# Last group of a graph layer pair on one core: z in banks 2 and 3, x1's power ahead of q's sum, u by halves, q's transposes between batches, stores on two queues

**Profiler page.** How to read it: one execution, slowest core, us unless ns; L and a number is a source line. 1 busy time by engine, 2 the same in 40 slices (tenths; PEclk the granted TensorE clock), 3 DMA queues, 4 the chain that set the end, 5 groups by cost and what they waited for, 6 DMA issues and landing times. The chain is left out here.

```text
span 406.6 us, 8038 instructions
## 1 busy us (share of the span) xinstructions
PE 394.6 (97%) x2696; PEld 357.6 (88%) x2696; DVE 336.5 (83%) x1098; ACT 283.5 (70%) x499; POOL 218.0 (54%) x200
## 2 busy tenths in 40 slices
PE   7999999999999999999999999999999999999893
PEld 6889989999898999989899998989999898999681
DVE  3477898897979889798988979798897979887875
ACT  3549575868859586885958678595868859584672
POOL 1835456565555656555565655556565555644122
PEclk9999999999999999999999999999999999999999
DMA  8821407140441615044161513416160441411102
GB/s 258 307 74 42 167 3 207 54 171 37 96 165 54 206 54 184 24 110 151 54 206 55 164 44 93 168 54 206 54 183 25 97 164 54 155 54 27 52 1 104
DMA packets 19489, 44.50 MB, mean 109 GB/s; under 512 B 4340, under 2 KB 4468, under 8 KB 19444
## 3 DMA queue, kind: packets, MB, share of 16 engines
q1 hardware_dynamic: 19016, 43.20, 32.4%
q10 hardware_dynamic: 432, 0.79, 0.5%
HBM read 35.56 MB, written 8.42 MB: 108 GB/s over the span
## 5 line engine op out<-in xcount | busy, mean ns | idle before, releaser
L271 PE MATMUL ps<-w_hi,h_lo 128*128 128x258 f32 x256 | 74.0, 289 | 0.0
L271 PE MATMUL ps<-w_hi,h_hi 128*128 128x258 f32 x256 | 73.0, 285 | 0.0
L271 PE MATMUL ps<-w_lo,h_hi 128*128 128x258 f32 x256 | 72.3, 282 | 0.0
L999 POOL TENSOR_TENSOR q<-sq 128x512 f32<-128x512 f32 x31 | 43.2, 1395 | 41.2 <-ACT sq L520 41.2
L271 PE MATMUL ps<-zt_hi,w_lo 128*128 128x512 f32 x128 | 53.6, 419 | 0.0
L513 ACT ACTIVATE h<-ps,vec_cols 128x512 f32<-128x512 f32 x64 | 43.8, 685 | 13.1 <-PE ps L271 11.4
L988 POOL TENSOR_TENSOR u_lo<-u,u_hi 128x512 fp32r<-128x512 f32 x28 | 36.2, 1291 | 29.4 <-ACT u_hi L527 24.9
L271 PE MATMUL ps<-zt_hi,w_hi 128*128 128x512 f32 x128 | 50.7, 396 | 0.0
L271 PE MATMUL ps<-zt_lo,w_hi 128*128 128x512 f32 x128 | 50.5, 395 | 0.0
L543 ACT ACTIVATE x<-r,nmr,rstd 128x256 f32<-128x256 f32 x64 | 33.3, 591 | 23.2 <-DVE nmr L722 23.2
L271 PEld LDWEIGHTS ps<-w_lo,h_hi 128*128 128x128 f32 x256 | 48.8, 191 | 0.0
(11 more groups left out here) (132 smaller groups left out, 1110.9 us busy)
## 6 DMA issues: line engine op xcount, KB each, us to landing
xt_in<-in_xt SPq DMA_DIRECT2D x16, 512.0 KB, 7.5
x_in<-in_x SPq DMA_DIRECT2D x16, 512.0 KB, 7.1
out_x<-y SPq DMA_DIRECT2D x15, 512.0 KB, 2.6
at_in<-in_adj_t SPq DMA_DIRECT2D x16, 256.0 KB, 5.2
a_in<-in_adj SPq DMA_DIRECT2D x16, 256.0 KB, 5.4
mask_in<-in_nodemask SPq DMA_DIRECT2D x16, 256.0 KB, 6.0
dn_rows<-dn_dram SPq DMA_DIRECT2D x16, 256.0 KB, 4.7
f<-in_w_t SPq DMA_DIRECT2D x2, 512.0 KB, 9.1
```

Source lines behind the costliest of these rows:

```text
L271: mm = nc.tensor.matmul(o, w[a], m[b], start=first and j == 0, stop=last and j == 2)
L999: Q.tensor_tensor(q1[:, half, :], sq[:, 2 * half, :], sq[:, 2 * half + 1, :], ALU.add).then_inc(s["q1_ready"], 1)
```

**Starting point.**

- median of 3 runs: 407.97 us
- the profiled execution's own time: 408.4 us
- its span in the profile: 406.6 us
- PE (TensorE matmul) busy: 394.6 us, 97%
- DVE (VectorE) busy: 336.5 us, 83%
- ACT (ScalarE) busy: 283.5 us, 70%
- POOL (GpSimd) busy: 218.0 us, 54%
- granted TensorE clock, 0 to 399 us: 1.00 of full speed
- granted TensorE clock, last 7.2 us: 0.90

**Reference program.**

```python
# x: (64, 128, 256), adj: (64, 128, 128), nodemask: (64, 128)
q, k = split(x @ Wqk); v = x @ Wv
w = nodemask / sqrt(256) * einsum('bid,bid->bi', q, adj_times_k)
x1 = layernorm(x + softmax(w, axis=1)[:, :, None] * v)
def hypergraph_conv(x, adj, W, b):
    H = (adj != 0); w = adj[:, 0, :]
    Dn = inverse(H @ w); Be = inverse(H.sum(axis=1))
    return Dn * (H @ (Be * (H.T @ (x @ W.T)))) + b
h = relu(hypergraph_conv(x1, adj, W1, b1))         # 512 hidden features
y = hypergraph_conv(layer_norm(h, gamma, beta), adj, W2, b2)
out = layernorm(x1 + (y + x1))
```

**Modification.** Only the 15th step (`last_step`, or `late`/`early`) and the tail behind it change.

- z of group 15 is written to banks 2 and 3 instead of 4 and 5, and no longer waits for the ScalarE copies of u0 of group 14 (`u0_ready`).
- On GpSimd, the power that makes x1's scale goes ahead of q's sum in the 15th step, and the sum waits for `nmr1_ready`. On TensorE, q's transposes in this step come behind the fourth second-layer product instead of ahead of it.
- The hidden norm and u of group 14 are made in two halves, and GpSimd's power for them comes ahead of the power of group 13's last norm. Of the last norm's statistics of group 13, two of four graphs are taken in the 15th step as before; the other two, the aggregates, and the bias (`final_bias`, which waits for GpSimd's power) now stand behind zt_low of group 15 and ahead of base and f of group 14.
- ScalarE's last norm of group 13 comes behind the first hidden block of group 15 instead of ahead of it.
- `base_rows(end)` comes ahead of group 14's final statistics instead of behind q's sums. In `w2_last` q's transposes come between graphs 1 and 2 of the last batch instead of ahead of the batch.
- The statistics of the end are reordered: the second half's statistics come ahead of the first half's variance. The output of the last group leaves as one store of graphs 0 and 1, issued by ScalarE, and one store each for graphs 2 and 3, issued by SyncE; before, SyncE issued two stores of two graphs.

```diff
@@ -153,6 +153,7 @@
...
         ps_last_q = ps[:, 7, :].rearrange("p (g n) -> p g n", g=GR)
+        ps_last_zt = ps[:, 2:4, :]
         ps_end = ps[:, 4:6, :].rearrange("p a (b d) -> p (a b) d", d=D)
@@ -226,10 +227,9 @@
...
 
-            def store_half(g, ks, sem, count):
+            def store_one(g, k, sem, count):
                 sp.wait_ge(sem, count)
-                sp.dma_start(out[g.n, :, ks[0]:ks[-1] + 1, :], y[:, g.par, ks[0]:ks[-1] + 1]).then_inc(
-                    stored[g.par], 16)
+                sp.dma_start(out[g.n, :, k:k + 1, :], y[:, g.par, k:k + 1]).then_inc(stored[g.par], 16)
 
@@ -258,10 +258,10 @@
...
             store(Group(0, NG - 2))
-            store_half(Group(0, NG - 1), HALVES[0], s["y_ready"], (NG - 1) * GR + 2)
-            store_half(Group(0, NG - 1), HALVES[1], s["y2_ready"], 2)
+            store_one(Group(0, NG - 1), 2, s["y2_ready"], 1)
+            store_one(Group(0, NG - 1), 3, s["y2_ready"], 2)
             sp.wait_ge(stored[0], 16 * (NG // 2))
-            sp.wait_ge(stored[1], 16 * (NG // 2 + len(HALVES) - 1))
+            sp.wait_ge(stored[1], 16 * (NG // 2 + 2))
 
...
         def _(pe):
@@ -350,14 +350,15 @@
...
 
-            def z_product(g):
+            def z_product(g, o=ps_zt):
 
                 pe.wait_ge(s["gp_ready"], g.n + 1)
-                wait(pe, s["u0_ready"], g.n * GR)
+                if g.n < NG - 1:
+                    wait(pe, s["u0_ready"], g.n * GR)
                 for k in range(GR):
...
                     for c in range(DC):
-                        mm = nc.tensor.matmul(ps_zt[:, c, k * N:(k + 1) * N], x1[:, g.par, k, c * P:(c + 1) * P],
+                        mm = nc.tensor.matmul(o[:, c, k * N:(k + 1) * N], x1[:, g.par, k, c * P:(c + 1) * P],
                                               gp[:, g.par, k, :], start=True, stop=True)
@@ -399,11 +400,11 @@
...
                 for hc in range(HC):
-                    if hc == HC - 1:
-                        pe.wait_ge(s["h_ready"], g.n * HC + HC)
-                        q_transposes(g, ps_last_q)
                     pe.wait_ge(s["h_lo_ready"], g.n * HC + hc + 1)
                     for k in range(GR):
+                        if hc == HC - 1 and k == 2:
+                            pe.wait_ge(s["h_ready"], g.n * HC + HC)
+                            q_transposes(g, ps_last_q)
                         mm = split_product(ps[:, LAST_BANK[k], 0:W2N],
@@ -457,8 +458,11 @@
...
                     w2_product(g, k)
-                q_transposes(g, ps_q)
+                if not early:
+                    q_transposes(g, ps_q)
                 w2_product(g, 3)
+                if early:
+                    q_transposes(g, ps_q)
 
@@ -480,7 +484,7 @@
...
             end = Group(0, NG - 1)
-            z_product(end)
+            z_product(end, ps_last_zt)
             pe.wait_ge(s["r1_ready"], NG * GR)
@@ -502,10 +506,10 @@
...
 
-            def zt_high(g):
+            def zt_high(g, zt=ps_zt):
                 act.wait_ge(s["z_done"], g.n + 1)
                 for c in range(DC):
-                    nc.scalar.copy(zt_hi[:, c, :], ps_zt[:, c, :]).then_inc(s["zt_hi_ready"], 1)
+                    nc.scalar.copy(zt_hi[:, c, :], zt[:, c, :]).then_inc(s["zt_hi_ready"], 1)
 
             def hidden(g, hc):
@@ -536,10 +540,10 @@
...
 
-            def x1_apply(n):
+            def x1_apply(n, ks=ALL):
                 act.wait_ge(s["nmr1_ready"], n.n + 1)
                 wait(act, s["base_ready"], n.n - 1)
-                for k in range(GR):
+                for k in ks:
                     nc.scalar.activation(x1[:, n.par, k, :], r1[:, k, :], ACT.Identity, bias=nmr1[:, k:k + 1],
@@ -623,15 +627,18 @@
...
             end = Group(0, NG - 1)
-            zt_high(end)
-            final_norm(Group(0, NG - 3))
+            zt_high(end, ps_last_zt)
             for hc in range(HC):
...
                     squares(end, hc // 2)
+                if hc == 0:
+                    final_norm(Group(0, NG - 3))
             u_copy(end, ALL, LAST_BANK)
...
             final_norm(end, HALVES[0], ps_end)
+            act.wait_ge(s["y_ready"], (NG - 1) * GR + 2)
+            act.dma_start(out[end.n, :, 0:2, :], y[:, end.par, 0:2]).then_inc(stored[end.par], 16)
 
...
         def _(dve):
@@ -732,10 +739,10 @@
...
 
-            def zt_low(g):
+            def zt_low(g, zt=ps_zt):
                 for c in range(DC):
                     dve.wait_ge(s["zt_hi_ready"], g.n * DC + c + 1)
-                    V.tensor_tensor(zt_lo[:, c, :], ps_zt[:, c, :], zt_hi[:, c, :].bitcast(F32),
+                    V.tensor_tensor(zt_lo[:, c, :], zt[:, c, :], zt_hi[:, c, :].bitcast(F32),
                                     ALU.subtract).then_inc(s["zt_lo_ready"], 1)
...
             def hidden_low(g, hc):
@@ -804,14 +811,19 @@
...
 
-            def final_aggregate(g, ks=ALL):
-                part = slice(ks[0], ks[-1] + 1)
-                done = g.n * GR + ks[-1] + 1
-                dve.wait_ge(s["st2_ready"], done)
+            def final_aggregate(g):
+                final_means(g)
+                final_variances(g)
+
+            def final_means(g, ks=ALL):
+                dve.wait_ge(s["st2_ready"], g.n * GR + ks[-1] + 1)
                 for k in ks:
...
                 ins.then_inc(s["mv2_ready"], len(ks))
-                dve.wait_ge(s["mv2_ready"], done)
+
+            def final_variances(g, ks=ALL):
+                part = slice(ks[0], ks[-1] + 1)
+                dve.wait_ge(s["mv2_ready"], g.n * GR + ks[-1] + 1)
                 V.tensor_scalar(ve2[:, part], mv2[:, part, 1], EPS / 4.0, None, ALU.add).then_inc(
@@ -851,9 +863,10 @@
...
                 x1_bias(n)
-                final_stats(last)
-                final_aggregate(last)
+                final_stats(last, HALVES[0])
                 square_sums(g, ps_q)
+                for ks in HALVES:
+                    hidden_stats(g, ks)
 
             def step(g, n, m, last, read):
@@ -921,29 +934,34 @@
...
             end = Group(0, NG - 1)
-            hidden_stats(Group(0, NG - 2))
+            for ks in HALVES:
+                u_rows(Group(0, NG - 2), ks)
+            zt_low(end, ps_last_zt)
+            final_stats(Group(0, NG - 3), HALVES[1])
+            final_aggregate(Group(0, NG - 3))
             final_bias(Group(0, NG - 3))
-            u_rows(Group(0, NG - 2))
-            zt_low(end)
             base_rows(Group(0, NG - 2))
...
             hidden_low(end, 1)
+            base_rows(end)
             final_stats(Group(0, NG - 2))
...
             square_sums(end, ps_last_q)
-            base_rows(end)
             final_bias(Group(0, NG - 2))
...
                 u_rows(end, ks, Group(0, NG - 2))
-            for ks in HALVES:
-                final_stats_last(end, ks)
-                final_aggregate(end, ks)
+            final_stats_last(end, HALVES[0])
+            final_means(end, HALVES[0])
+            final_stats_last(end, HALVES[1])
+            final_variances(end, HALVES[0])
+            final_means(end, HALVES[1])
+            final_variances(end, HALVES[1])
             final_bias(end, HALVES[0])
@@ -1032,10 +1050,15 @@
...
                 square_pair(g, 1)
+                if late:
+                    x1_rstd(n)
+                    pool.wait_ge(s["nmr1_ready"], n.n + 1)
                 square_blocks(g)
-                x1_rstd(n)
                 if late:
-                    final_rstd(last)
+                    for ks in HALVES:
+                        hidden_rstd(g, ks)
+                else:
+                    x1_rstd(n)
                 if m:
@@ -1061,7 +1084,7 @@
...
             end = Group(0, NG - 1)
-            hidden_rstd(Group(0, NG - 2))
+            final_rstd(Group(0, NG - 3))
             pool.wait_ge(s["u_ready"], (NG - 1) * GR)
```

**Estimate beforehand.** The last group's chain of hand-overs between engines, with TensorE's unbroken stretch in its middle, sets the end; +1.7 - 0.5 - 0.35 - 0.2 = about +0.65 us on 407.97 us gives 408.6 us, range 407.1 to 409.7 us.

**Effect.** The edit cost 0.65% of the run time.

The changed kernel took 410.81 us (410.44 to 411.13, 6 runs) against 408.05 us before in the same session: ratio 1.0065, 95% interval 1.0055 to 1.0076, so 2.8 us slower. Its profiled execution took 410.85 us, with a span of 409.0 us against 406.6 us.

The account below looks back on a forecast made before the run.

Parts of the forecast that it names:

- the start of the tail gets earlier: Start of the last group's tail: u of group 14 ends at 381.5 us, first hidden block starts about 0.95 us earlier.
- f is late: Ahead of the third hidden block: f of group 14 ends at 387.9 us, 1.7 us later; TensorE idles almost 3 us.
- The 2.6 us put between u and f by the sum: VectorE, group 14: statistics 0.70, aggregates and variance 0.65, wait for GpSimd's power about 1.1, bias 0.2 us.
- Behind it TensorE again runs without a gap, so all of that 1.7 us reaches the base product: TensorE from the third hidden block on: no gap, so f's 1.7 us delay passes on whole to the base product.
- the base product: At the base product the 0.48 us wait for base goes, taken as -0.5 us, leaving about 1.2 us.
- 0.35 us from the reordered statistics and 0.2 us from the smaller last store: End of the kernel: reordered statistics remove about 0.35 of a 0.46 us wait; smaller last store saves an estimated 0.2 us.
- The stated way to slower: VectorE's lower parts of h and q's sum come too late for q's transposes, stalling TensorE: 409.3 us; slower, chance 0.38.
- The stated way to faster: f ends near its old time, so the 0.95 us and the tail's gains stand: near 406.5 us; faster, chance 0.2.

**Why the prediction was wrong.**

The forecast was 408.6 us, within 0.2% of 407.97 us, and the kernel takes 410.81 us. The late f and the idle TensorE were foreseen; the size of the loss wasn't, mostly because the idle stretch was priced only by its length, and in part because two gains at the end didn't come.

**The cause.** The changed list of VectorE puts the rest of group 13's last norm, with its 1.25 us wait for GpSimd's power, ahead of f of group 14, and f holds the third hidden block of the last group. TensorE, that had finished the second block 1.35 us earlier than before (384.45 against 385.80 us, last starts), idled 2.86 us for it. With that norm put back where it was on VectorE, GpSimd and ScalarE and all else left changed, the kernel took 406.16 us; that placement alone costs 4.65 us and turns a gain of about 1.8 us (408.00 to 406.16 us) into a loss of 2.8 us. In the profiles 2.98 us of it are the later start of the third block, and 1.57 us are the work behind it at the lower clock level.

**Right: the start of the tail gets earlier.** The forecast had u of group 14 end at 381.5 us and the first hidden block start 0.95 us earlier. u ended at 381.06 us and the block started at 381.81 instead of 383.15 us, 1.34 us earlier, 0.4 us more than forecast. The trace has all three reasons that were given: x1's variance takes 0.17 us instead of 1.10 us once GpSimd's power stands ahead of its sum of q, z no longer waits for the copies of u0, and the second half of the power runs beside u's rows. No run took them apart.

**Right: f is late.** The forecast had f end at 387.9 us, 1.7 us later than before, and almost 3 us of idle TensorE. f ended at 387.65 us, 1.50 us later, and the idle stretch was 2.86 us. The 2.6 us put between u and f by the sum were, from the profile, statistics, aggregates and variance from 382.18 to 383.61 us, and the wait and bias to 385.02 us, 2.8 us in all. With group 13's norm put back, u's end and f's end were 3.76 us apart, as before the change (3.75 us).

**Wrong: "Behind it TensorE again runs without a gap, so all of that 1.7 us reaches the base product".** This is the step that failed: it lets the work behind the idle stretch take as long as before, so the sum has nothing for the clock. There was no gap, but the work ran slower. The granted clock fell from 1.00 to 0.51 in 389.0 to 392.4 us, which is from the upper of TensorE's two levels, 2.4 GHz, to the lower, 1.2 GHz, after 2.86 us in which TensorE did nothing and 1.3 us in which it worked. From the third hidden block to the last second product passed 10.55 us instead of 9.13 us. With 12 matmuls without use put into the idle stretch the clock stayed at 1.00, the same work took 8.98 us, and the kernel 409.05 us, though f ended 6.58 us after u, against 6.59 us in the changed kernel. With group 13's norm put back and no idle stretch it took 8.98 us too. So the price of the idle stretch was its length and 1.57 us more. This term was missing from the sum, and it is the largest part of the 2.2 us by which the forecast fell short: against the kernel before, the profiles have 1.42 us here and 0.47 us of gains at the end that didn't come; f, 0.2 us less late than forecast, took a little back, and most of the remaining 0.4 us is that the profiled run of the kernel before was itself 0.35 us above its median. The fall isn't the same in every run: with the two old stores put back, the same idle stretch and 10.52 us stand in the profiled run (410.34 us, mean granted clock 0.992), but one other run took 409.3 us at a mean of 0.999 and one 411.67 us at 0.988. In the kernel before TensorE had idled 1.49 us ahead of z, and with only the bias of group 13 moved behind f it idled 1.43 us; in both the granted clock stayed at 1.00. The Trainium skill, "TensorE: Matmul & The Clock Gate", Part 1, gives these two levels and a start each 426.7 ns for matmuls of 512 columns at the lower and each 215.7 ns at the upper. The trace agrees with the first (0.42 to 0.43 us) and has 0.23 us for the second in this kernel.

**Right in size: the base product.** The forecast took 0.5 us off for the wait of the base product (base added into PSUM ahead of c2). This 0.48 us wait went away. In its place the first c2 waited 0.37 us for u, probably because q's transposes now come later; from the last second product to the first c2 the gain was 0.43 us, where the sum had 0.5 us.

**Wrong: 0.35 us from the reordered statistics and 0.2 us from the smaller last store.** The 0.2 us was an estimate with no row behind it, and no run shows it. The statistics did what was said: from the first c2 to VectorE's last y passed 5.49 us (400.62 to 406.11) instead of 5.96 us. But from the first c2 to the end of the span the gain was 0.08 us. The end followed the first stores and not the last y. ScalarE writes y of graphs 0 and 1; from its last y to the end of the span were 3.21 us before (403.39 to 406.6), 3.27 us after (405.73 to 409.0) and 3.14 us with the two old stores (405.36 to 408.5), while from VectorE's last y they were 2.50, 2.89 and 2.78 us. And ScalarE's y came only 0.14 us earlier after the first c2 (5.11 instead of 5.25 us). In the changed kernel graph 2's y was ready at about the same time: SyncE issued its store at 405.68 us, ScalarE that of graphs 0 and 1 at 405.76 us. The queue view of the changed kernel, 401 to 410 us in 40 slices, shows what follows it:

```profile
GB/s 0 36 0 273 419 382 400 419 400 37 0 0 0 0 0 0 0 0 0 0 0 0 0 0 141 350 392 364 400 314 328 41 0 0 0 0 0 0 0 0
```

The second burst is the 512 KB of the last group, at 314 to 400 GB/s for some 1.5 us, about what it is before as well. If the data of all stores moves in one burst at that rate, an earlier last store ends it little earlier. This fits all three kernels, but it is argued and not shown: no run took the rate and the time to landing apart.

**The stated way to slower didn't come about.** It was that q's sum would come too late for its transposes and stall TensorE again, at 409.3 us. But q was ready at 395.89 us and the transposes started at 397.21 us. The slower clock isn't what made the room: with the idle stretch filled q was ready at 394.25 us and the transposes started at 395.27 us. With only group 13's bias put behind f the low parts of h did become the brake: TensorE idled 1.43 us for f and later 1.23 us for h, and the kernel took 409.41 us. ScalarE had to wait for the bias and do group 13's norm, 2.08 us, ahead of the second hidden block. Moving the wait off one engine's list passed it to the other.

**The stated way to faster** was f near its old time, at 406.5 us. With group 13's norm put back f came 1.48 us earlier than in the kernel before (384.67 against 386.15 us), and the kernel took 406.16 us. The forecast's own terms, 0.95 us at the start and 0.5, 0.35 and 0.2 us at the end, add up to 2.0 us and 406.0 us, and not to 406.5 us; that it came out near is partly luck, as the start gave more than was said and the end less.

**What to carry to other kernels.**

Where it can stand elsewhere, an instruction that waits for another engine should not stand in an in-order list ahead of one that the bottleneck needs next, however early its own input is there: here one bias with a 1.25 us wait, and the norm that belongs to it, cost 4.65 us of 411. When a change opens an idle stretch on TensorE, price it twice, by its length and by the work behind it at the lower clock level, and look in the trace of the kernel at hand for the idle stretches that it got through at full clock. And judge a gain in the last stage at the end of the span, not at the last instruction of one engine: here VectorE's last y came 0.47 us earlier after the first c2, and the end 0.08 us.

**What the runs showed of the hardware.**

- An idle stretch of 2.86 us on TensorE was followed, 1.3 us after work resumed, by 3.4 us at a granted clock of 0.51, at a cost of 1.57 us; filled with useless matmuls of 512 columns it was not. In a second trace, with the old stores, the same idle stretch was followed by a granted clock of 0.55 from 389.0 to 392.4 us. Idle stretches of 1.43 and 1.49 us were followed by no fall. One run with the old stores had a mean granted clock of 0.999 and took 409.3 us, so the fall may not come every time.
- GpSimd's power on 128x4 elements took 1.01 us where VectorE only waited, and 1.92 us where it started beside VectorE's 1.23 us addition of x1 and b2 (base), in the kernel with the bias moved behind f. The Trainium skill, "SBUF — State Buffer", section "Who interferes with whom", says that a VectorE instruction with two inputs in SBUF contends with a GpSimd instruction that reads SBUF, as its second input comes through a shared read interface. The two durations agree with it; no run here took the inputs apart.
- VectorE's variance of x1 took 1.10 us beside GpSimd's sum of q, ending when that ended, and 0.17 us with the sum moved behind it (the profiles before and after).
